# The 64-wide products of a patch convolution put on alternating halves of the PSUM rows

**Profile.** How to read it: one execution, slowest core, us unless ns; L and a number is a source line. 1 busy time by engine, 2 the same in 40 slices (tenths; PEclk the granted TensorE clock), 3 DMA queues, 4 the chain that set the end, 5 groups by cost and what they waited for, 6 DMA issues and landing times.

```text
span 123.3 us, 2295 instructions
## 1 busy us (share of the span) xinstructions
PE 109.8 (89%) x845; PEld 74.5 (60%) x845; DVE 69.1 (56%) x144; ACT 47.8 (39%) x106; POOL 64.6 (52%) x66
## 2 busy tenths in 40 slices
PE   6997979958898999999999999999999999958950
PEld 4755628656244475668787667767898865524430
DVE  0058399855799980346695205542164329745982
ACT  4273622074000041715953475223301336614653
POOL 8990399103579889999999994820000000064000
PEclk9999999999999999999999999999999999995596
DMA  3940180000000000000000000000000000010005
GB/s 107 276 23 9 30 152 9 0 5 0 0 0 3 0 0 5 0 0 0 0 3 0 5 0 0 3 5 0 0 0 0 0 0 5 0 30 5 0 0 191
DMA packets 7532, 2.67 MB, mean 22 GB/s; under 512 B 5838, under 2 KB 7008, under 8 KB 7521
## 3 DMA queue, kind: packets, MB, share of 16 engines
q1 hardware_dynamic: 7233, 2.10, 7.4%
q10 hardware_dynamic: 288, 0.43, 1.0%
HBM read 1.93 MB, written 0.59 MB: 20 GB/s over the span
## 4 chain that ended last, share of the span: by engine, by line
PE 54%; DVE 28%; issue 7%; ACT 2%; DMA 2%; POOL 2%; SPq 1%; DVEq 1%; ACTq 0%; POOLq 0%
DVE prods L1253 7%; PE PS L900 6%; PE PS L829 6%; PE PS L617 5%; PE PS L746 5%; PE PS L731 5%; PE PS L884 4%; DVE prods L1284 4%; PE PS L911 4%; PE PS L875 3%; DMA fw<-in_L_ffn_ffn_w 2%; PE PS L724 2%; PE PS L687 2%; PE PS L795 2%; PE PS L966 2%
## 5 line engine op out<-in xcount | busy, mean ns | idle before, releaser
L419 POOL TENSOR_TENSOR y<-x,h 128x192 f32<-128x192 f32 x6 | 3.3, 600 | 28.2 <-DVE h L1243 28.2
L1059 ACT ACTIVATE sq<-PS 128x288 f32<-128x288 f32 (+2 forms) x16 | 6.4, 416 | 25.4 <-PE PS L731 18.4
L617 PE MATMUL PS<-sq 128*128 128x288 f32 (+1 forms) x44 | 14.6, 452 | 1.1 <-POOL sq L500 1.1
L1284 DVE TENSOR_TENSOR prods<-PS,vpad 128x432 f32<-128x432 f32 x24 | 12.8, 600 | 1.9 <-PE PS L746 1.6
L540 POOL TENSOR_TENSOR prods<-prods 128x576 f32<-128x576 f32 x8 | 11.8, 1483 | 3.0 <-DVE prods L1284 2.8
L731 PE MATMUL PS<-prods,cst 128*128 128x288 f32 x44 | 12.4, 420 | 0.2 <-POOL prods L540 0.2
L731 PEld LDWEIGHTS PS<-prods,cst 128*128 128x128 f32 x44 | 7.8, 189 | 5.5 <-POOL prods L540 1.9
L617 PEld LDWEIGHTS PS<-sq 128*128 128x128 f32 x44 | 8.3, 208 | 4.2 <-POOL sq L500 1.1
L526 POOL TENSOR_TENSOR prods<-q_sb,kpad 128x576 f32<-128x576 f32 x6 | 7.7, 1328 | 4.9 <-ACT kpad L1093 4.9
L568 POOL TENSOR_TENSOR x<-x,prods 128x576 f32<-128x576 f32 x7 | 9.9, 1409 | 0.5
L1079 ACT ACT_TABLE_LOAD x7 | 9.0, 1283 | 2.2 <-PEq L1499 1.7
(11 more groups left out here) (169 smaller groups left out, 212.5 us busy)
## 6 DMA issues: line engine op xcount, KB each, us to landing
result<-y SPq DMA_DIRECT2D x2, 288.0 KB, 2.1
prods<-in_x SPq DMA_DIRECT2D x2, 144.0 KB, 2.9
prods<-in_x ACTq DMA_DIRECT2D x1, 288.0 KB, 3.7
cst<-consts SPq DMA_DIRECT2D x1, 271.0 KB, 3.1
ew<-in_L_ffn_weight SPq DMA_DIRECT2D x4, 64.0 KB, 6.9
ew<-in_L_ffn_weight SPq DMA_DIRECT2D x1, 256.0 KB, 7.1
cst<-consts SPq DMA_DIRECT2D x1, 160.0 KB, 2.9
cst<-consts ACTq DMA_DIRECT2D x1, 128.0 KB, 2.8
```

Source lines behind the costliest of these rows:

```text
L617: nc.tensor.matmul(PS[:, bank, 0:width], sq[:, 0, 0:P], sq[:, 0, 0:width], start=True, stop=True)
L1284: nc.vector.tensor_tensor(prods[:, t, m * TRI:(m + 1) * TRI, q * QS:(q + 1) * QS].rearrange("p n (r c) -> p n r c", c=WW), PS[:, ring(2 * ...
```

**Starting point.**

| | before |
|---|---|
| device time, median of 3 runs | 128.01 us (125.37 to 128.32) |
| profiled execution, its own time | 125.14 us |
| its span | 123.3 us |
| TensorE matmul busy | 109.8 us, 89% |
| VectorE busy | 69.1 us, 56% |
| ScalarE busy | 47.8 us, 39% |
| chain that ended last, by engine | TensorE 54%, VectorE 28% |
| TensorE in the stretch 88 to 100 us | 12.00 of 12.00 us busy, granted clock 1.00 |

**Computes.**

```python
x = x + _L1_conv_ref(_ln_c(x), ...)          # third block
# inside _L1_conv_ref, r = 9
x = einsum('bchw,oc->bohw', x, Wconv) + bconv
x = pad(x)                                    # 24 -> 27
x = x.reshape(B, C, r, h, r, w).transpose(0, 1, 3, 5, 2, 4).reshape(B, C, h * w, r * r)
a = x @ Wa.T + ba;  b = x @ Wb.T + bb;  c = x @ Wc.T + bc
y = a @ (swapaxes(b, -1, -2) @ c) / r
# back to (B, C, 24, 24), padding cut off
t = t + _L1_ffn_ref(_ln_t(t), ...)            # fourth block: steps whose operation is argmax(h[0, 0, :19])
```

**Change tried.** The products of patch `2i` go to PSUM rows 0 to 63 as before, and those of patch `2i + 1` to rows 64 to 127 of the same bank; in `yv_quad` the groups of a quad alternate in the same way. VectorE and ScalarE then read each half of the rows by an instruction of its own. The last 4 image-channels of all patches are multiplied by the folded matrix in one product of 36 columns at the end. The transposes of half `t = 0` come after the fourth quad's products and wait for three copies; the fifth quad, the filler products and half `t = 1` follow.

```diff
+        bc_rows = sb("bc_rows", [P, B * C])          # was [V2, B * C]
 # pixels_out
-                    for p in range(2 * i, min(2 * i + 2, NPT)):
-                        last = nc.tensor.matmul(PS[0:V2, i, ((p % 2) * T + t) * P:((p % 2) * T + t + 1) * P],
+                    for k in range(pair(i)):
+                        p = 2 * i + k
+                        last = nc.tensor.matmul(PS[V2 * k:V2 * (k + 1), i, t * P:(t + 1) * P], y[:, t, p * V2:(p + 1) * V2], conv_bd[:, :],
 # mab_product
-                nc.tensor.matmul(PS[:, bank, 0:n], mab[:, :], runs(xT, i), start=True, stop=True)
-                nc.tensor.matmul(PS[:, bank, n:n + pair(i) * END], mab[:, :], tail(xT, i), start=True, stop=True).then_inc(u_done, 1)
+                last = nc.tensor.matmul(PS[:, bank, 0:n], mab[:, :], runs(xT, i), start=True, stop=True)
+                if i == PAIRS - 1:
+                    pe.wait_ge(tail_rdy, PAIRS)
+                    last = nc.tensor.matmul(PS[:, bank, n:n + GW_END], mab[:, :], xT[:, ALL * GW:], start=True, stop=True)
+                last.then_inc(u_done, 1)
 # yv_quad
-                    last = nc.tensor.matmul(PS[0:V2, YV_BANK[k], i * GW:i * GW + w], gram[0:w, g0 + i, w:w + V2],
+                    last = nc.tensor.matmul(PS[V2 * (i % 2):V2 * (i % 2 + 1), YV_BANK[k], i // 2 * GW:i // 2 * GW + w], gram[0:w, g0 + i, w:w + V2],
 # order on TensorE
-            for k in (2, 3, 4):
-                yv_quad(k)
-            keep_clock(1, 5)
-            pe.wait_ge(yv_rdy, 5)
-            for t in range(T):
-                ... nine transposes of half t
+            yv_quad(2)
+            yv_quad(3)
+            pe.wait_ge(yv_rdy, 3)
+            turn_back(0)
+            yv_quad(4)
+            keep_clock(1, 5)
+            pe.wait_ge(yv_rdy, 5)
+            turn_back(1)
 # ScalarE, after the folded products
-                nc.scalar.copy(u_tail(i), PS[:, bank, n:n + pair(i) * END]).then_inc(u_rdy, 1)
+                if i == PAIRS - 1:
+                    last = nc.scalar.copy(uT[:, ALL * GV:ALL * GV + GW_END], PS[:, bank, n:n + GW_END])
 # ScalarE, yv_copy: one copy for each half of the rows
+                for r in range(2):
+                    first = (g0 + r) * GRP
+                    last = nc.scalar.copy(by_group(first, full // 2), PS[V2 * r:V2 * (r + 1), YV_BANK[k], 0:full // 2 * GW]
 # VectorE: one addition for each patch, then one for its last 4 image-channels
+                for k in range(pair(i)):
+                    rows = slice(V2 * k, V2 * (k + 1))
+                    last = nc.vector.tensor_tensor(by_patch(xT[0:V2, :], i)[:, k, :, :],
+                                                   PS[rows, i, 0:ALL * GRP].rearrange("k (g j) -> k g j", j=GRP),
+                                                   bc_rows[rows, 0:ALL * GRP].rearrange("k (g j) -> k g j", j=GRP), ALU.add)
+                last.then_inc(xT_rdy, 1)
+                for k in range(pair(i)):
+                    p, rows = 2 * i + k, slice(V2 * k, V2 * (k + 1))
+                    last = nc.vector.tensor_tensor(xT[0:V2, ALL * GW + p * END:ALL * GW + (p + 1) * END], PS[rows, i, ALL * GRP:B * C],
+                                                   bc_rows[rows, ALL * GRP:], ALU.add)
+                last.then_inc(tail_rdy, 1)
```

More of the change, by code:

```diff
@@ L164, in metaformer @@
         mab = sb("mab", [P, P])
-        bc_rows = sb("bc_rows", [V2, B * C])
+        bc_rows = sb("bc_rows", [P, B * C])
         xT = sb("xT", [P, B * C * NPT])
@@ L253, in metaformer @@
         wc_rep = sem("wc_rep")
+        tail_rdy = sem("tail_rdy")
         waited, wide_first = sem("waited"), sem("wide_first")
@@ L388, in u_runs @@
             return uT[:, 0:ALL * GV].rearrange("k (g q) -> k g q", q=GV)[:, :, 2 * i * GRP:(2 * i + pair(i)) * GRP]
-        def u_tail(i):
-            return uT[:, ALL * GV + 2 * i * END:ALL * GV + (2 * i + pair(i)) * END]
         def gram_cells(k, n):
@@ L400, in by_patch @@
             return a[:, 0:ALL * GW].rearrange("k (g p j) -> k p g j", g=ALL, p=NPT)[:, 2 * i:2 * i + pair(i), :, :]
-        def tail(a, i):
-            return a[:, ALL * GW + 2 * i * END:ALL * GW + (2 * i + pair(i)) * END]
         def gw_of(g):
@@ L449, in _ @@
             sp.dma_start(bc_rows[:, :].rearrange("k (b c) -> k b c", c=C),
-                         L1_conv_bconv.partition_broadcast(V2).unsqueeze(1).to_broadcast([V2, B, C])).then_inc(wconv_ld, 16)
+                         L1_conv_bconv.partition_broadcast(P).unsqueeze(1).to_broadcast([P, B, C])).then_inc(wconv_ld, 16)
             for e in range(TB):
@@ L873, in pixels_out @@
                     pe.wait_ge(y_rdy, 2 * T + t + 1)
-                    for p in range(2 * i, min(2 * i + 2, NPT)):
-                        last = nc.tensor.matmul(PS[0:V2, i, ((p % 2) * T + t) * P:((p % 2) * T + t + 1) * P],
-                                                y[:, t, p * V2:(p + 1) * V2], conv_bd[:, :],
+                    for k in range(pair(i)):
+                        p = 2 * i + k
+                        last = nc.tensor.matmul(PS[V2 * k:V2 * (k + 1), i, t * P:(t + 1) * P], y[:, t, p * V2:(p + 1) * V2], conv_bd[:, :],
                                                 start=True, stop=True, skip_group_check=True)
@@ L910, in yv_quad @@
                     w = gw_of(g0 + i)
-                    last = nc.tensor.matmul(PS[0:V2, YV_BANK[k], i * GW:i * GW + w], gram[0:w, g0 + i, w:w + V2],
-                                            gram[0:w, g0 + i, 0:w], start=True, stop=True)
+                    last = nc.tensor.matmul(PS[V2 * (i % 2):V2 * (i % 2 + 1), YV_BANK[k], i // 2 * GW:i // 2 * GW + w], gram[0:w, g0 + i, w:w + V2],
+                                            gram[0:w, g0 + i, 0:w], start=True, stop=True, skip_group_check=True)
                 last.then_inc(yv_done, 1)
@@ L924, in _, with turn_back @@
             gram_products(4)
-            for k in (2, 3, 4):
-                yv_quad(k)
-            keep_clock(1, 5)
-            pe.wait_ge(yv_rdy, 5)
             yv3 = yvT[:, :].rearrange("k (p b) -> k p b", p=NPT)
-            for t in range(T):
+            def turn_back(t):
                 for p in range(NPT):
@@ L1155, in _, with by_group @@
                 n, bank = pair(i) * GRP * ALL, (5 + i) % 8
-                nc.scalar.copy(u_runs(i), PS[:, bank, 0:n].rearrange("k (g q) -> k g q", g=ALL))
-                nc.scalar.copy(u_tail(i), PS[:, bank, n:n + pair(i) * END]).then_inc(u_rdy, 1)
+                last = nc.scalar.copy(u_runs(i), PS[:, bank, 0:n].rearrange("k (g q) -> k g q", g=ALL))
+                if i == PAIRS - 1:
+                    last = nc.scalar.copy(uT[:, ALL * GV:ALL * GV + GW_END], PS[:, bank, n:n + GW_END])
+                last.then_inc(u_rdy, 1)
+            def by_group(first, n):
+                a = yvT[:, first:first + GRP]
+                return bass.AP(a.tensor, a.offset, [a.ap[0], [2 * GRP, n], [B * C, NPT], [1, GRP]])
             def yv_copy(k):
@@ L1163, in yv_copy @@
                 yv4 = yvT[:, :].rearrange("k (p b) -> k p b", p=NPT)
-                last = nc.scalar.copy(yv4[:, :, g0 * GRP:(g0 + full) * GRP].rearrange("k p (g j) -> k g p j", j=GRP),
-                                      PS[0:V2, YV_BANK[k], 0:full * GW].rearrange("k (g p j) -> k g p j", g=full, p=NPT))
+                for r in range(2):
+                    first = (g0 + r) * GRP
+                    last = nc.scalar.copy(by_group(first, full // 2), PS[V2 * r:V2 * (r + 1), YV_BANK[k], 0:full // 2 * GW]
+                                          .rearrange("k (g p j) -> k g p j", g=full // 2, p=NPT))
                 if full < n:
-                    last = nc.scalar.copy(yv4[:, :, ALL * GRP:], PS[0:V2, YV_BANK[k], full * GW:full * GW + GW_END]
-                                          .rearrange("k (p j) -> k p j", p=NPT))
+                    last = nc.scalar.copy(yv4[:, :, ALL * GRP:], PS[0:V2, YV_BANK[k], GW:GW + GW_END].rearrange("k (p j) -> k p j", p=NPT))
                 last.then_inc(yv_rdy, 1)
@@ L1329, in _ @@
             dve.wait_ge(xT_ones, 3)
-            for i in range(5):
+            for i in range(PAIRS):
                 dve.wait_ge(pT_done, i + 1)
[L1332 to L1338, removed]
+                for k in range(pair(i)):
[9 more added lines that the diff above has]
+                last.then_inc(tail_rdy, 1)
             for k, (g0, n) in enumerate(QUADS):
```

**Predicted.** The prediction took TensorE as the limit in the patch convolution. Savings of 3.0 us (pair loop), 1.0 us (first two quads) and 0.6 us (last part), together 4.6 us of 128.0 us, gave 123.4 us, range 121.0 to 125.8 us.

**Outcome.** The edit cost 1.3% of the run time.

| | before | after |
|---|---|---|
| device time, median of 10 runs each | 126.2 us (125.37 to 128.92) | 128.01 us (126.64 to 129.77) |
| ratio to the kernel before | 1 | 1.0128, interval 1.0086 to 1.0169 |
| profiled execution, its span | 123.3 us | 124.8 us |
| first pixel product of the convolution starts | 78.13 us | 82.07 us |
| from there to the selection by the first token (MAX8) | 24.36 us | 21.50 us |

The kernel became slower by about 1.3%. (The kernel before was run seven times more beside it.

What follows compares the result with a forecast made beforehand.

Steps and rivals of the forecast that it cites:

- 64-wide products on the two halves of the PSUM rows overlap: In the convolution: neighbouring products in the two 64-row halves overlap, so a 64-wide record costs half of about 0.11 to 0.13 us.
- the sum: Whole forecast gain: 3.0 us in the pair loop, 1.0 us in two quads, 0.6 us in the last part; together 4.6 us.
- The loop over the pairs: Patch convolution's loop, repeating every 2.18 us: shorter periods with an earlier first pair give 3.0 us.
- the pixel records: Eight per period of the pair loop, 1.02 us before: each period loses 0.5 us of them.
- the tail product: Small product in each period of the pair loop, 0.12 us: its removal with its gaps saves about 0.25 us.
- The first two quads: Products of line 911 in the convolution: the first two quads lose 0.5 us each, 1.0 us together.
- The end: Last part of the convolution: products shrink from 2.38 to about 1.3 us, but ScalarE's copies limit the gain to 0.6 us.
- ScalarE's two copies of a quad: In the convolution's last part: two copies of 0.36 us for each quad become the wait.
- The rival named: In the convolution: the row halves do not overlap at 64 columns; about 126.5 us, within 2%; chance of within 2% 0.15.

**Why the prediction was wrong.**

**The main cause.** The change reads the bias rows on 128 partitions, and so doubles their load from 64 to 128 KB. That load is slow out of proportion to its size, and it lies in front of something early and unrelated. The kernel before with nothing but the doubled load took 130.64 us, 1.0371 times as long as without (1.0267 to 1.0475). The changed kernel with the load cut back to 64 KB and the second half copied on the chip took 124.23 us, 0.9822 of the kernel before (0.9693 to 0.9951), where the change as it stands took 128.01 us, 1.0128. The doubled load alone thus turns a gain into a loss.

**The step that failed.** The forecast summed only what the change does in the convolution, from 78 us on, and, without giving a reason, took all that lies ahead of it as untouched. The diff has the line that breaks this: `partition_broadcast(V2)` becomes `partition_broadcast(P)`. The bias rows are needed by VectorE at 79 us, so their load looked free. But the load counts on the same semaphore as six others, and TensorE waits for all seven near 21 us, before a product that doesn't use the bias at all. In the kernel before the product ran at 20.58 us without a wait. After the change the load landed at 23.26 us, TensorE had been idle for 1.9 us, its granted clock fell, and the 72 score products behind it took 4.00 us; with a 64 KB load and no wait they took 2.70 us. The convolution began at 82.07 us instead of 78.13 us. VectorE's products of the first block also began later in this profile, at 15.03 us instead of 14.26 us, but they explain none of the 3.94 us: after the change the chain of waits does not run through them. It runs through the load, which was issued at 8.51 us (8.52 us before) and landed after they had ended, at about 23.1 us.

**A second wait behind the first.** With the load on a semaphore of its own, for which only VectorE waits, the kernel took 129.36 us, 1.028 of the kernel before (1.0139 to 1.0421), so this did not help. TensorE then ran the product near 20.9 us and stood still for 3.65 us at 23.89 us. A packet on the queue for instructions came only at the end of the loads, at 26.20 us instead of 19.49 us. In the four profiles with the 128 KB load and such a stop (load on its own semaphore, filler products ahead of the wait, all products on one half of the rows, load last in the queue) TensorE went on 1.3 to 1.5 us after that packet's end. Four filler products, which are eight records, ahead of the stop moved it eight records back in the score products (from the last five to the last thirteen), so it is tied to a place in the instructions and not to data. From this it is inferred, not read, that the packet is TensorE's next block. The Trainium skill, "Runtime: NRT & Kernel Launch", section "Instruction fetch mechanics", says that a sequencer fetches its instructions in 16 KiB blocks over a DMA queue of its own and that crossing a block is mostly hidden. The trace agrees on the block (seven packets of 16 KB on the instruction queue) and not on "hidden": here TensorE stood still for 3.65 us, by the times above for one late block.

**In the convolution the mechanism was right, its size was not.** The forecast held that 64-wide products on the two halves of the PSUM rows overlap, and they do: eight records take 0.59 us instead of 1.02 us. The Trainium skill, "TensorEngine Tiling (Array Packing)", section "Theoretical Speedup", gives up to 2 times for a dimension of at most 64; this trace shows 1.7 times. With all products put back on one half of the rows, the way from the first pixel product to the choice of the token took 23.83 us, with alternating halves 21.49 us, and before the change 24.36 us. So 2.34 us come from the alternation and 0.53 us from the single tail product and the earlier transposes. The whole gain there is 2.86 us, where the sum had 4.6 us:

- The loop over the pairs was put at 3.0 us and gave 1.75 us (from the first pixel product to the first group product 8.27 us instead of 10.02 us). A period went from 2.18 to 1.63 us, 0.55 us less and not 0.75 us: the pixel records did not fall to half, and the tail product had only 0.12 us in the chain, where 0.25 us was counted.
- The first two quads were put at 1.0 us and gave 0.84 us (1.00 to 0.58 us each).
- The end was put at 0.6 us and gave about 0.2 us. ScalarE's two copies of a quad, 0.36 and 0.38 us, became the wait before the first half's transposes, as foreseen, and ate more of it.

**The range.** 121.0 to 125.8 us was built around 128.0 us, the median of three runs. Ten runs gave 126.2 us, so even the mechanism's full 4.6 us was taken from a base 1.8 us too high. With the load cut back the kernel took 124.23 us, which lies inside the range, but partly by luck: it gained about 2 us and not 4.6 us, from a base lower than the forecast's. The rival named, that the halves do not overlap, was the wrong one: the danger lay outside the stage.

**What to carry to other kernels.**

When a change widens a buffer that is filled by a broadcast load, follow that load: what shares its semaphore, what is queued with it, and when the first of those is waited for, even if the buffer itself is read much later. Where the copy can be made on the chip in an engine's idle time, load the small part only; here the copy took 0.48 us of VectorE at 70.1 us and moved nothing on the chain of waits. When a wait is removed and the engine then stands in "issue" at a fixed record, look at the queue for instructions before blaming the order of the work.

**What the hardware showed that was not expected.**

- The broadcast load of the bias rows, in packets of 128 bytes, went at about 10 GB/s, with a DMA share of 0.05 of 16 engines, less than the work of one. 128 KB landed 14.4 to 15.8 us after issue. The packet size alone does not explain it: 256 KB of expert weights, in packets of 128 bytes too, went at about 200 GB/s and landed 2.9 us after issue once nothing slow was ahead of them. What paces the broadcast is not settled by these traces.
- The packet taken for TensorE's block of instructions, on a queue of its own, ended at 19.49 us (20.27 us in the profile of the kernel with the on-chip copy) with a 64 KB bias load and between 25.4 and 27.2 us with 128 KB, in whatever order the loads were queued. Why a packet of another queue has to wait for that load is left open.
- TensorE's granted clock was 0.50 behind a stop of 3.65 us, and 0.66 in the mean of the 5 us behind an idle time of 1.9 us; with eight filler records in the wait and two shorter gaps of 0.9 and 1.3 us it stayed at 1.00.
